# Eight attentions of a decoder: one phase for each attention and its projections, or consecutive attentions as one pipeline of tiles

**Profiler page.** The page is one execution under the profiler, slowest core; times in us unless marked ns, Lnnn a source line. Parts: engine busy times, 40 slices in busy tenths (PEclk is TensorE's granted clock), DMA queues, the critical chain, the costliest instruction groups (busy, mean ns, idle before and its releaser), DMA issues. The chain is left out here.

```text
span 1585.8 us, 31819 instructions
## 1 busy us (share of the span) xinstructions
PE 1126.9 (71%) x13217; PEld 794.2 (50%) x13217; DVE 803.2 (51%) x2069; ACT 553.1 (35%) x946; POOL 282.4 (18%) x268
## 2 busy tenths in 40 slices
PE   3378599887978776667175836927888898886852
PEld 2255444355655444456164623915666676774521
DVE  4565333445545544336224755435656555563757
ACT  2244332234334222335032511215444434443541
POOL 0202000021120000020430203514322333320200
PEclk8597699968578899868585857957999999998975
DMA  4002276300000000000410023230000000000000
GB/s 190 1 27 103 63 189 192 93 1 1 1 1 2 2 2 2 0 1 21 154 53 1 2 90 113 62 102 2 2 2 2 2 2 2 2 2 0 2 1 13
DMA packets 31263, 59.75 MB, mean 38 GB/s; under 512 B 4456, under 2 KB 19432, under 8 KB 30768
## 3 DMA queue, kind: packets, MB, share of 16 engines
q1 hardware_dynamic: 25872, 46.52, 10.0%
q10 hardware_dynamic: 2688, 6.70, 1.1%
q0 software_dynamic: 2560, 4.49, 0.9%
HBM read 52.42 MB, written 9.77 MB: 39 GB/s over the span
## 5 line engine op out<-in xcount | busy, mean ns | idle before, releaser
L580 POOL TENSOR_TENSOR BIG<-KT,CS 128x512 f32<-128x512 f32 x64 | 64.4, 1036 | 548.7 <-SPq L166 424.0
L668 DVE TENSOR_REDUCE BIG<-PS 128x16 f32<-128x1024 f32 x64 | 78.3, 1224 | 102.3 <-PE PS L618 101.0
L714 ACT ACTIVATE BIG<-BIG 128x1024 f32<-128x1024 f32 x64 | 67.6, 1056 | 71.1 <-DVE BIG L669 70.4
L642 PE MATMUL PS<-VD,BIG 128*64 128x18 f32 x2048 | 82.3, 225 | 8.4 <-ACT BIG L708 8.0
L642 PEld LDWEIGHTS PS<-VD,BIG 128*64 128x64 f32 x2048 | 77.1, 156 | 20.5 <-issue 17.6
L629 PE MATMUL PS<-CS,BIG 128*128 128x128 f32 x512 | 84.1, 319 | 0.0
L708 ACT ACTIVATE BIG<-PS 128x512 f32<-128x512 f32 x128 | 71.4, 595 | 36.5 <-PE PS L629 35.1
L1419 DVE TENSOR_TENSOR BIG<-BIG 128x1024 f32<-128x1024 f32 x32 | 39.2, 1225 | 83.3 <-ACT BIG L1411 83.3
L669 DVE TENSOR_TENSOR BIG<-PS,BIG 128x1024 f32<-128x1024 f32 x64 | 78.3, 1224 | 2.2
L618 PE MATMUL PS<-BIG,QT 32*64 32x256 f32 x1024 | 57.5, 508 | 25.1 <-POOL BIG L580 16.9
L629 PEld LDWEIGHTS PS<-CS,BIG 128*128 128x128 f32 x512 | 71.7, 167 | 6.9 <-issue 3.8
(11 more groups left out here) (428 smaller groups left out, 2533.2 us busy)
## 6 DMA issues: line engine op xcount, KB each, us to landing
BIG<-gates_dram SPq DMA_DIRECT2D x64, 256.0 KB, 4.2
BIG<-L2f_w_dram SPq DMA_DIRECT2D x48, 128.0 KB, 3.3
WT<-weights_dram ACTq DMA_DIRECT2D x1, 4685.5 KB
BIG<-L0f_w_dram SPq DMA_DIRECT2D x16, 256.0 KB, 3.3
BIG<-L1f_w_dram SPq DMA_DIRECT2D x16, 256.0 KB, 5.6
BIG<-L3a_w_dram SPq DMA_DIRECT2D x1, 2048.0 KB, 7.9
xs_dram<-slots_dram SPq DMA_DIRECT2D x1, 1300.0 KB, 13.4
EXTRA<-xs_dram SPq DMA_DIRECT2D x15, 81.2 KB, 2.1
```

The lines of the kernel that those rows point to most:

```text
L580: pool.tensor_tensor(KM[t], KT[:, t * P:(t + 1) * P].unsqueeze(1).broadcast_to([P, GROUPS, P]), cst("gmask").unsqueeze(2).broadcast_to([P, ...
L642: mm = pe.matmul(mixed[q, 2 * j:2 * j + 2, :], PT[t % 2][:, j, q], VD[:, PER * t + b, j, :, :], start=True, stop=True)
L668: c.step(dve.tensor_reduce(m, S, AX.X, ALU.max))
L714: act.activation(EX[t % 3], EX[t % 3], ACT.Exp).then_inc(s["exped"], 1)
```

**Starting point.**

| what | us |
|---|---|
| time, median of three runs | 1582.87 |
| profiled execution: its own time | 1587.7 |
| profiled execution: its span | 1585.8 |
| TensorE busy | 1126.9 (71%) |
| VectorE busy | 803.2 (51%) |
| ScalarE busy | 553.1 (35%) |
| GpSimd busy | 282.4 (18%) |
| mean granted clock of TensorE | 0.809 |
| stretch 55.9 to 103.2 of the span: first attention (no bias) | 47.3, granted clock 0.78 |
| stretch 103.2 to 119.8: normalization and projections of the second | 16.6, granted clock 0.83 |
| stretch 119.8 to 166.8: second attention (relative positions) | 47.0, granted clock 0.75 |
| stretch 166.8 to 172.5: normalization behind it | 5.7, granted clock 0.50 |
| from one exponential to the next, late in the first attention (88.61, 92.03, 95.57) | 3.42 and 3.54 |
| the same, late in the second (151.91, 155.99, 160.07) | 4.08 and 4.08 |
| the same, early in the second, at the low clock (130.99, 137.00, 143.53) | 6.01 and 6.53 |

**Reference program.**

```python
def _layernorm(x, axis=-1, eps=1e-05):
    m = jnp.mean(x, axis=axis, keepdims=True)
    v = jnp.var(x, axis=axis, keepdims=True)
    return (x - m) / jnp.sqrt(v + eps)
...
    def _mha(x, bias, mem, wq, bq, wk, bk, wv, bv, wo, bo):
        b, t, h = x.shape
        q = (x @ wq + bq) * HD ** (-0.5)
        k = mem @ wk + bk
        v = mem @ wv + bv
        split = lambda z: z.reshape(z.shape[0], z.shape[1], NH, HD).transpose(0, 2, 1, 3)
        logits = jnp.einsum('bhqd,bhkd->bhqk', split(q), split(k)) + bias
        w = jax.nn.softmax(logits, axis=-1)
        o = jnp.einsum('bhqk,bhkd->bhqd', w, split(v))
        o = o.transpose(0, 2, 1, 3).reshape(b, t, h)
        return o @ wo + bo
```

**Change tried.** A function `chain` takes a list of attentions and lets their tiles run through one pipeline in one phase: the first two attentions of the decoder (L0), the three of the second block (L1), and the remaining three each by itself (L1f, L2x, L3x). In it the input of each tile is normalized, transposed and projected two to five steps ahead of its scores, tile by tile, and the normalization for the part behind the last attention runs in the same pipeline (`post`). Means and variances are VectorE's, the inverse square root is a guess by integer arithmetic on VectorE and three Newton steps of four small instructions on GpSimd, which also normalizes the tiles, in pairs. Transposed input, keys and values of a tile are made in quarters of PSUM bank 7, beside the transposed output of another tile; queries in bank 6, beside mix and projection. ScalarE copies input, keys and values out after the exponential of the step, VectorE copies the queries. Each bank is written by TensorE and then read by one engine, in turns. What warms up GpSimd's reduction for the last feed-forward part stands behind GpSimd's part of the last chain (`beside`).

```diff
--- before.py
+++ after.py
...
-        def normalize_and_project(q_item, k_item, values, counted):
-
-
-            with phase("stat", "rooted", "normed", "turned", "copied", "twice", "made", "evac", "vmade", "vevac") as (block, s):
...
-        def attend(wo, dst, bias=None, bias_row=None, value_bias=None):
...
+        def chain(layers, post=None, load=None, beside=None):
+            n = TILES * len(layers)
+            layer = lambda v: layers[v // TILES]
+            last = layers[-1]
+            normal = [v for v in range(n) if layer(v).norm is not None]
+            if post is not None:
+                normal += list(range(n, n + TILES))
+            made = [v for v in range(n) if layer(v).weights is not None]
+            rowed = [v for v in range(n) if layer(v).row is not None]
+            paired = [v for v in normal if v % 2 == 1]
+            upto = lambda group, v: sum(x <= v for x in group)
+            tile_cols = lambda t: slice(t * P, (t + 1) * P)
+            FIRST, END = -5, n + 6
+            names = ("masked", "scored", "vec", "subbed", "exped", "turned", "copied", "mixed", "normed", "oturned", "ocopied",
+                     "projected", "added", "based", "guessed", "refined", "xn", "xturned", "htout", "qmade", "qout", "kvmade", "kout", "vout",
+                     "rel", "beside")
+            with phase(*names) as (block, s):
...
+                out_of, q_of = PS[:, 6, 256:384], PS[:, 6, 384:512]
+                on_of, x_of, k_of, v_of = (PS[:, 7, i * P:(i + 1) * P] for i in range(4))
+
+                def steps(*order):
+
+                    for step in range(FIRST, END):
+                        for stage, lag, group in order:
+                            if step - lag in group:
                                 stage(step - lag)
+
+                every = range(n)
...
+                    def normalize_inputs(v):
+                        k = upto(normal, v)
+                        pool.wait_ge(s["guessed"], k // 2)
+                        pair = slice(v % TILES - 1, v % TILES + 1)
+                        y, x, z = rstd[:, pair], NV[:, pair], NV[:, TILES:TILES + 2]
+                        for i in range(3):
+                            for ins in (lambda: pool.tensor_tensor(z, y, y, ALU.mult), lambda: pool.tensor_tensor(z, z, x, ALU.mult),
+                                        lambda: pool.tensor_scalar(z, z, 1.5, None, ALU.add),
+                                        lambda: pool.tensor_tensor(y, y, z, ALU.mult)):
+                                c.step(ins())
+                        for u in (v - 1, v):
+                            t = u % TILES
+                            x = layer(u).norm[0] if u < n else post[0]
+                            if u - TILES in normal:
+                                pool.wait_ge(s["xturned"], upto(normal, u - TILES))
+                            pool.tensor_scalar(XN[:, t, :], x[:, t, :], mv[:, t, 0:1], rstd[:, t:t + 1],
+                                               ALU.subtract, ALU.mult).then_inc(s["xn"], 1)
+
+                    steps((mask_keys, -1, every), (add_row, 0, rowed), (normalize_inputs, -5, paired))
+                    if beside is not None:
+                        beside(pool, s["beside"])
...
+                    def seventh_bank_is_read(step):
+                        for name, group, v in (("ocopied", every, step - 3), ("htout", normal, step + 2),
+                                               ("kout", made, step + 1)):
+                            if upto(group, v):
+                                pe.wait_ge(s[name], upto(group, v))
+                        if upto(made, step + 1):
+                            pe.wait_ge(s["vout"], 2 * upto(made, step + 1))
+
+                    def turn_out(v):
+                        pe.wait_ge(s["normed"], v + 1)
+                        seventh_bank_is_read(v + 2)
+                        pe.transpose(on_of, ON[v % 2], ident).then_inc(s["oturned"], 1)
+
+                    def turn_input(v):
+                        pe.wait_ge(s["xn"], upto(normal, v))
+                        seventh_bank_is_read(v - 3)
+                        pe.transpose(x_of, XN[:, v % TILES, :], ident).then_inc(s["xturned"], 1)
+
+                    def make_keys_and_values(v):
+                        a, t = layer(v), v % TILES
+                        if v >= TILES and t == 0:
+                            pe.wait_ge(rest_loaded, REST)
+                        seventh_bank_is_read(v - 2)
+                        pe.wait_ge(s["htout"], upto(normal, v))
+                        pe.matmul(k_of, a.weights[1], a.memory[:, tile_cols(t)], start=True, stop=True)
+                        wv = a.weights[2].rearrange("p (j r e) -> p r j e", j=8, r=2)
+                        for b in range(PER):
+                            for r in range(2):
+                                mm = pe.matmul(v_of[r * SEQ:(r + 1) * SEQ, b * SEQ:(b + 1) * SEQ].rearrange("p (j e) -> p j e", j=8),
+                                               a.memory[:, t * P + b * SEQ:t * P + (b + 1) * SEQ], wv[:, r],
+                                               start=True, stop=True)
+                        mm.then_inc(s["kvmade"], 1)
...
+                    def make_queries(v):
+                        sixth_bank_is_read(v - 2)
+                        pe.wait_ge(s["htout"], upto(normal, v))
+                        pe.matmul(q_of, layer(v).weights[0], HT[:, tile_cols(v % TILES)], start=True, stop=True)\
+                          .then_inc(s["qmade"], 1)
...
+                    steps((scores, 0, every), (turn_out, 2, every), (turn_input, -3, normal), (make_keys_and_values, -2, made),
+                          (turn_probs, 1, every), (project_out, 2, every), (make_queries, -2, made), (mix, 1, every))
...
+                    def average_input(v):
+                        t = v % TILES
+                        x = layer(v).norm[0] if v < n else post[0]
+                        if v >= TILES:
+                            dve.wait_ge(s["added"], v - TILES + 1)
+                        c.step(dve.bn_stats(stats[:, t, :], x[:, t, :]))
+                        if t % 2 == 0:
+                            if v - TILES in normal:
+                                dve.wait_ge(s["xn"], upto(normal, v - TILES + 1))
+                            c.step(dve.bn_aggr(mv[:, t, :], stats[:, t, :]))
+                            return
+                        c.step(dve.bn_aggr(mv[:, t, :], stats[:, t, :]))
+                        eps = layer(v).norm[1] if v < n else post[1]
+                        x, y = NV[:, t - 1:t + 1], rstd[:, t - 1:t + 1]
+                        c.step(dve.tensor_scalar(x, mv[:, t - 1:t + 1, 1], eps, None, ALU.add))
+                        c.step(dve.tensor_scalar(y.bitcast(INT), x.bitcast(INT), -0.5, float(0x5f3759df), ALU.mult, ALU.add))
+                        dve.tensor_scalar(x, x, -0.5, None, ALU.mult).then_inc(s["guessed"], 1)
...
+                    def keep_queries(v):
+                        t = v % TILES
+                        if v >= TILES and t == 0:
+                            dve.wait_ge(rest_loaded, REST)
+                        bias, factor = layer(v).query
+                        sixth_bank_is_written(v - 2)
+                        dve.tensor_scalar(QT[:, tile_cols(t)], q_of, 0.0 if bias is None else bias, factor,
+                                          ALU.add, ALU.mult).then_inc(s["qout"], 1)
...
+                    steps((shift, 0, every), (average_input, -5, normal), (normalize_mix, 1, every), (add, 2, every),
+                          (keep_queries, -2, made))
...
+                    def seventh_bank_is_written(step):
+                        for name, group, v in (("oturned", every, step - 2), ("xturned", normal, step + 3),
+                                               ("kvmade", made, step + 2)):
+                            if upto(group, v):
+                                act.wait_ge(s[name], upto(group, v))
...
+                    def copy_input(v):
+                        seventh_bank_is_written(v - 3)
+                        o = HT[:, tile_cols(v % TILES)]
+                        if v >= n and post[2] is not None:
+                            ins = act.activation(o, x_of, ACT.Identity, bias=post[3], scale=post[2])
                         else:
+                            ins = act.activation(o, x_of, ACT.Copy)
+                        ins.then_inc(s["htout"], 1)
...
+                    def keep_values(v):
+                        t = v % TILES
+                        for r in range(2):
+                            rows = slice(r * SEQ, (r + 1) * SEQ)
+                            act.activation(VD[rows, PER * t:PER * t + PER, :, r, 0:HD],
+                                           v_of[rows, :].rearrange("p (b j e) -> p b j e", b=PER, j=8), ACT.Copy)\
+                               .then_inc(s["vout"], 1)
+
```

(144 more changed lines are left out.)

189 lines of the change are left out of this document (68 added, 121 removed).

**Effect.** The kernel now needs 4.6% more time.

| | us (median) | ratio to the kernel before, 95% interval |
|---|---|---|
| before, run beside it | 1584.92 | |
| after | 1658.6 (1650.85 to 1665.47) | 1.0464 [1.0413, 1.0516] |

A forecast was written before the change was run, and what follows sets the result against it. Steady attention tiles were taken as paced by VectorE and TensorE together; removed fills against longer tiles summed to about -14 us, giving 1569 us, between 1535 and 1608 us.

The forecast's parts named there:

- The gap between attentions: Between attentions of a chain: the pipeline fills go, two in L1 (27.5 and 25.4 us) and one in L0.
- the wait for GpSimd: Where inputs are normalized: TensorE, in order, stands about 2 us for every pair, making 6 us a tile.
- the sum: Attention stages: L1 -25, L0 -10, L1f +8, L2x +5, L3x +8 us, together about -14.
- The strongest way to the slower side: Waits for GpSimd and ScalarE keep TensorE's clock low; L1's 23 steps take 8 us, not 5.9; time near 1615 us.
- The single attentions: L1f, L2x and L3x, one attention each: +8, +5 and +8 us.
- The shorter fill: Ahead of a chain: about 7 us less, since one tile is projected instead of eight.
- The warm-up of GpSimd's reduction: L3x: it now follows GpSimd's last normalization, given as the reason for +8 us.
- ScalarE's copies behind the exponential: In each tile's step: they hold bank 7 from TensorE, within an estimated 5.0 to 5.6 us a tile.
- The seven products more for a tile: TensorE, each tile: transpose, keys, four value products and queries add about 1.5 us at 0.33 us each.

**Why the prediction was wrong.**

**The cause of the outcome.** The kernel took 1658.6 instead of 1584.9 us because TensorE, which works in program order, waits for GpSimd once for nearly every pair of normalized tiles, and because its clock is low behind most of these waits. The trace shows 119.4 us of such waits. With one Newton step in place of three on GpSimd, and all else equal, the kernel took 1548.05 us, 0.984 of the kernel before instead of 1.046. With no Newton step it took 1515.62 us (0.962), and the waits were 25.7 us. Between three steps and none lie 0.084 of the ratio, 133 us, and 94 of these are the waits; that the rest is the clock fits the runs but was not measured for the whole kernel. With the transposes of the tiles behind the last attentions two steps later and no work removed, the kernel took 1617.91 us (1.027), and with 14 additional transposes in the wait, which only keep TensorE busy, 1618.61 us (1.028). The Trainium skill says in "PSUM — Partial Sum Buffer", section "Engine vs sequencer instructions", that matmuls start and complete in program order; the trace agrees, since eight transposes of another tile's probabilities, whose exponential had ended at 396.59, started only at 402.12, behind the transpose that had waited 2.67 us, until 400.59.

**The gap between attentions (right, its size in part luck).** Forecast was that the chain removes the two fills between the three attentions of the second block (L1), 27.5 and 25.4 us from exponential to exponential. It does; L1 gained 18.8 us where 25 had been forecast. The 23 steps between its 24 tiles were forecast at about 5.9 us and took 148.0, 6.4 each. Two errors cancel in this: the first twelve, with normalization, took 8.0 us each, and the eleven behind them 4.7. And L1 is the only stage in which TensorE's granted clock rose, from 0.73 to 0.80. Before, seven steps of its second attention ran wholly at the low clock although TensorE was busy in 44.07 of 44.18 us:

```profile
398.51:442.69 44.18, 44.07 (x448) 32.43 (x448) 22.65 (x36) 17.22 (x27) 4.56 (x5) 0.51 0.01 2
```

A step took 6.3 us there, against 4.08 in the third attention at the full clock. By these numbers the low clock cost about 16 us of L1's time before, an estimate; the forecast did not name it.

**The step that failed: the wait for GpSimd, its price and its place in the sum.** Forecast was that TensorE stands about 2 us for every pair while GpSimd's twelve dependent instructions run, which makes 6 us of a tile. That TensorE would stand there was right. But the price was too low: the twelve took 3.4 us and the first normalized tile 0.8 us more, and a pair cost 5.5 us in the first twelve tiles of L1 (95.9 us with three Newton steps, 63.3 with none, six pairs), waits and the lower clock together. And the price was worked out for L1 alone, which has eight of the 36 pairs. The other chains, two attentions in the first block (L0) and one each in L1f, L2x and L3x, stood in the sum with -10, +8, +5 and +8 us, and no wait was worked out for them. They waited 24.2, 12.5, 29.9 and 27.2 us and took +16.6, +14.5, +27.9 and +35.7: 84 of the 90 us between forecast and measurement.

**What the sum left out.** The clock stood in it only as 8 us at the start of L1. But a wait brings the lower clock: the row of eight transposes took 1.09 us before a wait of 2.67 us and 1.97 behind it, and the step around it 9.09 us. With the wait filled by 14 transposes the step took 7.80 us, the granted clock over the first twelve steps of L1 was 0.96 instead of 0.72, and they took 77.2 us instead of 95.9. So of the 32.7 us by which they exceed the kernel without Newton steps, about 18.7 are the clock and 14.0 the wait. In the whole kernel the wait is the larger part (94 of 133 us), and filling it gave back 0.018 of the ratio, 29 us. The strongest way to the slower side named this, waits that keep TensorE at its low clock, with 8 us for each of the 23 steps of L1. That came true for the first twelve steps only; its time of 1615 us was too low because it gave the other chains nothing, and nearly all of the error lay in them. The Trainium skill describes in "TensorE: Matmul & The Clock Gate", section "HAM oscillation — how this bites in real kernels", bursts of products that each start at the low clock because a wait precedes each; the trace agrees, with the 1.97 us behind a wait for GpSimd in the place of a DMA.

**The single attentions.** There was no gap in L1f, L2x and L3x to remove. The shorter fill, forecast at 7 us for a chain, came only in L1 (from the first statistics to the first exponential 18.0 us instead of 24.0). In L2x it was 17.1 us after 17.0, since the first normalized tile waits for the Newton steps: with none of them the fill of L2x took 12.3 us. ScalarE's first and last exponential of L2x, before and after:

```profile
883.90 1.06 ACT L714 ACTIVATE BIG<-BIG 128x1024 f32<-128x1024 f32 x1 [3.75 <-DVE BIG L669]
...
910.75 1.06 ACT L714 ACTIVATE BIG<-BIG 128x1024 f32<-128x1024 f32 x1 [0.60 <-DVE BIG L669]
```

```profile
893.29 1.06 ACT L826 ACTIVATE BIG<-BIG 128x1024 f32<-128x1024 f32 x1 [3.42 <-DVE BIG L720]
...
942.49 1.05 ACT L826 ACTIVATE BIG<-BIG 128x1024 f32<-128x1024 f32 x1
```

The seven steps between them took 49.2 us instead of 26.9, and from the last one to the next part it took 22.4 us instead of 17.0, since the last pair waits for GpSimd as well. In L0 a gap was removed too, but its 15 steps took 99.0 us, 6.6 each, so that a forecast gain of 10 us became a loss of 16.6.

**The warm-up of GpSimd's reduction (right).** What warms up GpSimd's reduction was forecast to stand behind the last normalization, as the reason for +8 us in L3x. In the last chain, the timeline after of ScalarE, GpSimd and VectorE:

```profile
1588.03 0.28 ACT L807 ACTIVATE HT<-PS 128x128 f32<-128x128 f32 x1 [0.74 <-PE PS L646]
1593.10 0.38 POOL L2204 PARTITION_ALL_REDUCE EXTRA<-EXTRA  x1 [5.85 <-issue]
1594.14 1.22 DVE L2286 TENSOR_REDUCE EXTRA<-HT 128x1 f32<-128x1024 f32 x1 [12.07 <-PEq L186]
```

From the end of the last copy to the next part 5.8 us go by; before it was 2.0 (copy to 1519.83, next part at 1521.78). That is 3.9 us, small beside the 27.2 us of waits in this chain.

**ScalarE's copies behind the exponential (no cost found).** They were forecast to hold the bank from TensorE. With them ahead of the exponential the kernel took 1654.73 us, no different. A tile that is projected but not normalized took 4.74 us; one that is also normalized, in the kernel without Newton steps, took 5.05 (its scores began at 345.31 and 350.36), at the lower end of the 5.0 to 5.6 forecast. The seven products more for a tile were put at 1.5 us "at 0.33 us each", which would make 2.3; in that trace they took about 1.3.

What the runs leave open: the kernel with the full three Newton steps and no wait was not built, so how far the chain with all its arithmetic would come below the kernel before is not measured. One step (0.984) and none (0.962), which leave part or all of the refinement out, show only what the wait costs.

**What to carry to other kernels.**

In a software pipeline over tiles a side chain costs by its length and by the step in which its result is wanted: count from the instruction that starts the chain to the engine that waits for it in order, place the consumer that many steps later, and look at what stands behind the chain on its own engine. Work the wait out for every place where the pipeline runs, and not for one of them. Price a repeated wait of TensorE twice, once as the wait and once as the products behind it at the lower clock, and look at the same row of products before and behind it in the trace. Merging phases pays where a pipeline empties between them; a phase that stands alone only inherits the longer tile.

**What the runs showed of the hardware.**

- Behind a wait of 2.67 us on TensorE in the middle of dense work the clock was low (eight transposes 1.97 instead of 1.09 us). Waits of 0.29 us (with one Newton step) and of 1.06 us (behind 14 transposes put in as filling) were followed by products at the full clock. The length of the wait alone does not decide it, since in the kernel after a wait of 0.86 us was followed by the low clock too:

```profile
417.03 0.40 PE L646 MATMUL PS<-CS,XNR 128*128 128x128 f32 x1 [0.86 <-POOL XNR L583]
...
418.56 1.97 PE L669 MATMUL PS<-CS,BIG 128*128 128x128 f32 x8
```

- The low clock also came without waits: in the kernel before, 44.18 us with TensorE busy in 44.07 of them had a granted clock of 0.51.
- Filling the wait with products that do nothing made the kernel faster, by 0.018 of the ratio, though the input came no earlier.
- On GpSimd an instruction on two elements a partition took 0.20 to 0.25 us, and a dependent one began 0.27 to 0.34 us after the one before; twelve took 3.4 us. On VectorE the like took 0.17 us at a distance of 0.20 us. Normalizing a tile of 128 columns took 0.80 us on GpSimd; VectorE had needed 2.14 us for eight.
